# Edges coded as minus one and minus zero, read in place by TensorE, and put back by POOL

**Profile.** The page is one execution under the profiler, slowest core; times in us unless marked ns, Lnnn a source line. Parts: engine busy times, 40 slices in busy tenths (PEclk is TensorE's granted clock), DMA queues, the critical chain, the costliest instruction groups (busy, mean ns, idle before and its releaser), DMA issues.

```text
span 1587.5 us, 25248 instructions
## 1 busy us (share of the span) xinstructions
PE 1332.1 (84%) x9769; PEld 953.7 (60%) x9769; DVE 1092.8 (69%) x3226; ACT 437.8 (28%) x833; POOL 50.2 (3%) x75
## 2 busy tenths in 40 slices
PE   0016088888889899999899999799999996899996
PEld 0015077777777688888644444355555555788885
DVE  5988489999999444545343444247777668999996
ACT  0054555555553222222212122122222221001010
POOL 3000000000000000000000000000000000000000
PEclk9998599999999899999999999899999997999998
DMA  7127876667666211111321111400000012111110
GB/s 226 48 74 158 180 255 213 218 210 232 222 211 221 75 50 36 50 35 51 107 75 41 40 41 38 135 14 14 14 14 18 14 37 97 41 41 32 37 41 25
DMA packets 125065, 145.89 MB, mean 92 GB/s; under 512 B 19296, under 2 KB 84880, under 8 KB 122768
## 3 DMA queue, kind: packets, MB, share of 16 engines
q1 hardware_dynamic: 100272, 135.74, 27.1%
q10 hardware_dynamic: 24672, 8.52, 2.7%
HBM read 112.47 MB, written 31.75 MB: 91 GB/s over the span
## 4 chain that ended last, share of the span: by engine, by line
issue 83%; DVE 14%; PE 1%; POOL 1%; POOLq 0%; DMA 0%; ACT 0%; DVEq 0%; SPq 0%
DVE GH L742 4%; PE ps L1563 1%; DVE GH L751 1%; DVE GH L746 1%; DVE AT L748 1%; DVE GH L730 1%; DVE T L782 1%; POOL AT L510 1%; DVE AT L548 0%; DVE WA L1086 0%; DVE WA L1089 0%; DVE ST L1094 0%; DVE GH L1000 0%; POOL MV L518 0%; DMA F1R<-f 0%
## 5 line engine op out<-in xcount | busy, mean ns | idle before, releaser
L1563 PE MATMUL ps<-R,GH 128*128 128x264 f16 x6144 | 740.2, 280 | 15.8 <-DMA R<-rb_s 4.2
L1563 PEld LDWEIGHTS ps<-R,GH 128*128 128x128 fp8e4 x6144 | 603.8, 99 | 118.4 <-issue 7.7
L1622 PE MATMUL ps<-R,GH 128*128 128x512 f16 x2048 | 460.9, 381 | 16.8 <-DVE GH L864 9.1
L1622 PEld LDWEIGHTS ps<-R,GH 128*128 128x128 fp8e4 x2048 | 200.9, 98 | 248.0 <-issue 19.7
L1540 PE MATMUL ps<-IDB,STG 128*128 128x128 bf16 x1024 | 91.1, 229 | 188.0 <-ACT AT L1335 112.5
L1348 ACT ACTIVATE EV<-ps 128x264 f32<-128x264 f32 (+1 forms) x256 | 100.2, 436 | 406.5 <-PE ps L1563 185.8
L1540 PEld LDWEIGHTS ps<-IDB,STG 128*128 128x128 bf16 x1024 | 69.5, 102 | 207.6 <-ACT AT L1335 115.4
L1335 ACT ACTIVATE AT<-ps 128x1024 uint8<-128x1024 bf16 x128 | 130.4, 1022 | 129.8 <-PE ps L1540 129.7
L690 DVE TENSOR_SCALAR GH<-F1R,F2N 128x256 uint8<-128x256 f32 x512 | 148.1, 347 | 10.2 <-ACT AT L1335 10.2
L782 DVE SCALAR_TENSOR_TENSOR T<-EV 128x512 f32<-128x512 f32 x80 | 55.0, 688 | 49.7 <-ACT EV L1348 49.1
L1472 ACT ACTIVATE GH<-ps,COL 128x256 f32<-128x256 f32 x96 | 43.2, 501 | 152.5 <-PE ps L1663 152.5
(11 more groups left out here) (201 smaller groups left out, 924.8 us busy)
## 6 DMA issues: line engine op xcount, KB each, us to landing
STG<-in_adj_dram SPq DMA_DIRECT2D x256, 256.0 KB, 3.6
r_s<-AT ACTq DMA_DIRECT2D x4, 2048.0 KB, 14.6
R<-r_s SPq DMA_DIRECT2D x8, 1024.0 KB, 5.1
rb_s<-ST SPq DMA_DIRECT2D x16, 264.0 KB, 3.5
R<-rb_s SPq DMA_DIRECT2D x4, 1056.0 KB, 4.9
R<-r_s SPq DMA_DIRECT2D x4, 1056.0 KB, 8.2
F1R<-f SPq DMA_DIRECT2D x32, 128.0 KB, 3.3
r_s<-ST SPq DMA_DIRECT2D x32, 128.0 KB, 1.8
```

What stands on the lines that cost most here:

```text
L1563: ins = pe.matmul(ps[b][:, 0:RH], GHf[:, par, g, o:o + D], R3[:, jb, g * RH:(g + 1) * RH], start=jb == 0, stop=jb == T - 1, skip_group_che ...
L1622: ins = pe.matmul(ps[2 * (1 - par) + it][:], GHf[:, par, 0, o:o + D], R5[:, jb, :], start=jb == 0, stop=jb == T - 1)
```

**Starting point.**

| what | value |
|---|---|
| time of the profiled execution | 1589.81 us |
| span in the profile | 1587.5 us |
| granted clock of TensorE, mean | 0.957 |
| TensorE busy | 1332.1 us (84%) |
| VectorE busy | 1092.8 us (69%) |
| ScalarE busy | 437.8 us (28%) |
| POOL busy | 50.2 us (3%) |
| pass matmuls, 264 columns (L1563) | 6144, 280 ns mean |
| pass matmuls, 512 columns (L1622) | 2048, 381 ns mean |

**Computes.**

```python
def L0(x, h0, a, temp, adj):
    e = leaky_relu(x @ a[:F] + (x @ a[F:]).T, 0.2)
    U = softmax(where(adj > 0, e, NEG_INF), axis=1)
    prop_u = U @ x
    ...
    pu = U @ feat
    ...
def L1(h, adj): ...          # new_adj @ (tanh(h @ W_proj + b_proj) @ W_gcn)
def L2(x1, x2, adj): ...     # adj @ x1 and adj @ x2, three dense layers each, merged
def L3(input1, input2, adj): # like L0: masked softmax over leaky_relu(e1 + e2), @ input2
    ...
h = relu(layernorm(x)); x = x + L0(h, ...)
h = relu(layernorm(x)); x = x + L1(h, ...)
h = relu(layernorm(x)); x = x + L2(h, ...)
h = relu(layernorm(x)); x = x + L3(h, ...)
```

**Change tried.** An edge is stored as 0xB8 (minus one in fp8) instead of 0x38. The compare now gives 0x7F or 0x80, and an and in place leaves 0x38 (one) or 0x80 (minus zero) in `AT`, which TensorE reads directly as the second mask's weights. Only the mask of the positive edges is taken out into `GH`, by a shift and an and. Behind the second pass POOL sets every nonzero byte back to 0xB8, and passes "1" and "2" read `AT` in place, with a scale of -1 on eviction. ScalarE's eviction of the next strip's first half moves into the middle of `project`.

```diff
-FP8_ONE = 0x38
+EDGE = 0xB8
+SPLIT = 0x7F
-TAKE_0 = ((0x40, 0.5), (0x20, 8.0))
-TAKE_A = (0x18, 16.0)
-TAKE_3 = ((0x20, 8.0), (0x10, 32.0))
+POSITIVE = (1, 0x40)
+MASK_SCALES = (0.5, 1.0)
...
-            rstd("b")
+            def rstd(phase, after=lambda s: None):
+                for s in range(S):
                     pool.wait_ge(sm("var_" + phase), s + 1)
                     pool.tensor_tensor(MV[:, :, 3], MV[:, :, 2], col(MH).broadcast_to([128, 2]),
                                        ALU.pow).then_inc(sm("rstd_" + phase), 1)
+                    after(s)
+            def restore(s):
+                pool.wait_ge(sm("prod_b"), 2 * s + 2)
+                for ch in range(CH):
+                    at = AT[:, s * SB + ch * CB:s * SB + (ch + 1) * CB]
+                    pool.tensor_scalar(at, at, 0.0, float(EDGE), ALU.is_gt, ALU.mult).then_inc(sm("restored"), 1)
+            rstd("b", restore)
...
-                        ins = ts(GH[:, par, 0, jb * SW:(jb + 1) * SW], F1R[:, par, :], F2N[:, 0, jb:jb + 1],
-                                 float(FP8_ONE), ALU.is_gt, ALU.mult)
-                        if ch > 0 and jb % 8 == 2:
-                            code_edges(s, par, ch - 1)
-                        if ch > 0 and jb % 8 == 5:
-                            other_edges(s, par, ch - 1)
+                        ins = compare(GH[:, par, 1, jb * SW:(jb + 1) * SW], par, 0, jb)
+                        if ch > 0 and jb % 8 == 2:
+                            take_positive(s, par, ch - 1)
                     ins.then_inc(sm("v_mask"), 1)
-                    mask_edges(s, par, ch)
+                    dve.wait_ge(sm("v_mask"), s * 8 + (2 * ch + 1))
+                    code_edges(s, ch, gh_chunk(par, 1, ch))
...
-                tt(g0, g0, at_chunk(s, ch), ALU.bitwise_and).then_inc(sm("v_mask"), 1)
-                stt(at, gh_chunk(par, 0, ch), 2, at, ALU.logical_shift_left, ALU.bitwise_xor).then_inc(sm("coded_0"), 1)
-                ts(gh_chunk(par, 1, ch), at_chunk(s, ch), every(TAKE_0[1][0]), None, ALU.bitwise_and).then_inc(sm("masks_ready"), 1)
+            def compare(dst, par, layer, jb):
+                return ts(dst, F1R[:, par, :], F2N[:, layer, jb:jb + 1], float(SPLIT), ALU.is_gt, ALU.add)
+            def code_edges(s, ch, split):
+                at = at_chunk(s, ch)
+                tt(at, at, split, ALU.bitwise_and).then_inc(sm("v_mask"), 1)
+            def positive(s, par, ch):
+                return ts(gh_chunk(par, 0, ch), at_chunk(s, ch), POSITIVE[0], every(POSITIVE[1]),
+                          ALU.logical_shift_right, ALU.bitwise_and)
...
-                    for g in range(2):
-                        ins = ts(gh_chunk(par, g, ch), at_chunk(s, ch), every(take[g][0]), None, ALU.bitwise_and)
-                    ins.then_inc(sm("masks_ready"), 1)
+                    positive(s, par, ch).then_inc(sm("masks_ready"), 1)
...
-            def copy_strip(phase, s, par):
-                ...
...
+                scales = (-1.0,) if phase in "12" else MASK_SCALES
...
-                            ins = pe.matmul(ps[b][:, 0:RH], GHf[:, par, g, o:o + D], R3[:, jb, g * RH:(g + 1) * RH],
+                            left = ATf[:, s * SB + o:s * SB + o + D] if g else GHf[:, par, 0, o:o + D]
+                            ins = pe.matmul(ps[b][:, 0:RH], left, R3[:, jb, g * RH:(g + 1) * RH],
...
-                pe.wait_ge(sm("copy_" + phase), s + 1)
+                pe.wait_ge(sm("restored"), 4 * s + 4)
...
-                        ins = pe.matmul(ps[2 * (1 - par) + it][:], GHf[:, par, 0, o:o + D], R5[:, jb, :],
+                        ins = pe.matmul(ps[2 * (1 - par) + it][:], ATf[:, s * SB + o:s * SB + o + D], R5[:, jb, :],
```

More of the change, by code:

```diff
@@ L31 @@
 CODED = 2
-P2, P3 = 3 * CODED, 3 * (CH - CODED)
+P2, P3 = 2 * CODED, 2 * (CH - CODED)
 M0, M2 = 8 * S, (8 + P2) * S
-FP8_ONE = 0x38
+EDGE = 0xB8
+SPLIT = 0x7F
 every = lambda byte: byte * 0x01010101
-TAKE_0 = ((0x40, 0.5), (0x20, 8.0))
-TAKE_A = (0x18, 16.0)
-TAKE_3 = ((0x20, 8.0), (0x10, 32.0))
+POSITIVE = (1, 0x40)
+MASK_SCALES = (0.5, 1.0)
 EXP_BITS = 0x7F800000
@@ L61 @@
 prod_b ev_b ev_free_b xin_b xin_free_b x1_ready x1_stored r1_ready r1_stored var_b rstd_b norm_b hb_b ht_ps ht_sb pj_ps h2_sb g_ps hi_b
- rows3_in w8_in w8_ps w8t_ready copy_1 prod_1 ev_1 ev_free_1 xin_1 xb_ready xb_stored ay_ready ay_stored
+ rows3_in w8_in w8_ps w8t_ready restored prod_1 ev_1 ev_free_1 xin_1 xb_ready xb_stored ay_ready ay_stored
 r2_ready r2_stored var_1 rstd_1 norm_1 hi_1
- copy_2 prod_2 ev_2 ev_free_2 xin_2 xin_free_2 net_ps0 net_sb0 net_ps1 net_sb1 net_ps2 net_sb2 net_ps3 net_sb3 net_ps4
+ prod_2 ev_2 ev_free_2 xin_2 xin_free_2 net_ps0 net_sb0 net_ps1 net_sb1 net_ps2 net_sb2 net_ps3 net_sb3 net_ps4
 xc_ready xc_stored var_2 rstd_2 norm_2 hb_2 u3_wanted u3_made f1_done f1_ps f1b_stored
@@ L67 @@
 v_pro v_mask v_a v_b v_1 v_2 v_3 a_pro a_b a_1 g_pro
-coded_0 cleaned diag_made f1_row_ps f1_row bad_rows bad_any flag_ready g_rows g_weights g_turned g_copied g_added g_ax g_x v_g v_tiles
+diag_made f1_row_ps f1_row bad_rows bad_any flag_ready g_rows g_weights g_turned g_copied g_added g_ax g_x v_g v_tiles
 """
@@ L147, in build @@
         (MX0, MX3, AMY, AMX, AMG, SY, SX, SG, ISY, ISX, ISG, C0, C1, C2, C3, K2, BP, TG, KE1, KE2,
-         NM0, NM3, BIAS0) = range(23)
+         NM0, NM3, TINY) = range(23)
         B6 = 24
@@ L153, in build @@
         GHf = GH[:].bitcast(FP8)
-        GH16 = GH[:].bitcast(mybir.dt.uint16)
+        ATf = AT[:].bitcast(FP8)
         GHI = GH[:].bitcast(I32)
@@ L500, in _ @@
             g.did(pool.memset(COL[:, MH:MH + 1], -0.5))
+            g.did(pool.memset(COL[:, TINY:TINY + 1], TH))
             for w in (0, RH):
@@ L513, in _ @@
             pool.partition_all_reduce(COL[:, 0:5], SM[:, 0:5], 128, bass.bass_isa.ReduceOp.max).then_inc(sm("maxima_all"), 1)
-            def rstd(phase):
-                def body(s, par, k):
+            def rstd(phase, after=lambda s: None):
+                for s in range(S):
                     pool.wait_ge(sm("var_" + phase), s + 1)
@@ L519, in body @@
                                        ALU.pow).then_inc(sm("rstd_" + phase), 1)
-                with pool.Fori(0, S) as s:
-                    body(s, 0, 0)
-            rstd("b")
+                    after(s)
[5 more added lines that the diff above has]
+            rstd("b", restore)
             rstd("1")
@@ L684, in make_masks @@
                         dve.wait_ge(sm(f"f1_in{par}"), (k + 1) * 16)
-                        if not (s < 2):
-                            dve.wait_ge(sm("prod_a"), 2 * (s - 1))
                     dve.wait_ge(sm("at_ready"), s * 8 + (2 * ch + 2))
                     for jb in range(8 * ch, 8 * ch + 8):
-                        ins = ts(GH[:, par, 0, jb * SW:(jb + 1) * SW], F1R[:, par, :], F2N[:, 0, jb:jb + 1],
-                                 float(FP8_ONE), ALU.is_gt, ALU.mult)
+                        ins = compare(GH[:, par, 1, jb * SW:(jb + 1) * SW], par, 0, jb)
@@ L698, in make_masks @@
                 if CH - 1 in chunks:
-                    code_edges(s, par, CH - 1)
-                    other_edges(s, par, CH - 1)
-            at_chunk = lambda s, ch: AT[:, bass.ds(s * SB + ch * CB, CB)].bitcast(I32)
+                    take_positive(s, par, CH - 1)
+            at_chunk = lambda s, ch: AT[:, s * SB + ch * CB:s * SB + (ch + 1) * CB].bitcast(I32)
             gh_chunk = lambda par, g, ch: GHI[:, par, g, ch * (CB // 4):(ch + 1) * (CB // 4)]
-            def mask_edges(s, par, ch):
-                g0 = gh_chunk(par, 0, ch)
-                dve.wait_ge(sm("v_mask"), s * 8 + (2 * ch + 1))
-                tt(g0, g0, at_chunk(s, ch), ALU.bitwise_and).then_inc(sm("v_mask"), 1)
@@ L711, in code_edges @@
-            def code_edges(s, par, ch):
-                at = at_chunk(s, ch)
-                dve.wait_ge(sm("v_mask"), s * 8 + (2 * ch + 2))
-                stt(at, gh_chunk(par, 0, ch), 2, at, ALU.logical_shift_left, ALU.bitwise_xor).then_inc(sm("coded_0"), 1)
-            def other_edges(s, par, ch):
-                dve.wait_ge(sm("coded_0"), s * 4 + (ch + 1))
-                ts(gh_chunk(par, 1, ch), at_chunk(s, ch), every(TAKE_0[1][0]), None, ALU.bitwise_and).then_inc(sm("masks_ready"), 1)
@@ L722, in take_masks @@
-            def take_masks(s, par, chunks, take, coded, used):
-                dve.wait_ge(sm(coded[0]), coded[1])
+            def compare(dst, par, layer, jb):
+                return ts(dst, F1R[:, par, :], F2N[:, layer, jb:jb + 1], float(SPLIT), ALU.is_gt, ALU.add)
+            def code_edges(s, ch, split):
+                at = at_chunk(s, ch)
+                tt(at, at, split, ALU.bitwise_and).then_inc(sm("v_mask"), 1)
+            def positive(s, par, ch):
+                return ts(gh_chunk(par, 0, ch), at_chunk(s, ch), POSITIVE[0], every(POSITIVE[1]),
+                          ALU.logical_shift_right, ALU.bitwise_and)
@@ L726, in take_masks, with take_positive @@
```

(57 more changed lines are left out.)

**Effect.** New time over old: 1.144, so slower.

The changed kernel took 1817.4 us (median of 4 runs, 1816.1 to 1819.3) against 1588.2 us: 1.144 times the time, with a 95% interval of 1.142 to 1.146, or 229 us more. The profiled execution has a span of 1815.4 us, against 1587.5.

The account below looks back on a forecast made before the run. VectorE was taken to pace the first pass, TensorE the second, with POOL's restoring off the path. Gains of 28 + 3 (first pass) + 6 (fifth) made about 35 us, so 1553 us, 1532 to 1586 eight times in ten.

Parts of the forecast that it names:

- a chunk takes 1.9 us and a strip 7.5 ... Off the path, then.: Second pass: POOL's restoring, priced at its memset's rate, takes 7.5 us a strip, inside the strip's 14.5, so costs nothing.
- the chance of slower (0.14): Whole kernel: the prediction gave 0.14 to a slower end, against 0.82 for faster and 0.04 for within 0.2%.
- the forecast's 14.5 us a strip: Second pass: the time a strip was taken to last, from 177 matmuls per 20 us.
- The rival that was named: Second pass: restoring takes 18 us a strip, delaying the next rstd; 3.5 us a strip, 56 us, ending about 1609; slower 0.14.
- The first pass was forecast to gain 28 us: First pass: one 686 ns xor per chunk leaves VectorE, gaining some 2 us a strip, about 28 us over 14 strips.
- 3 at its start: Start of the first pass: a further gain of perhaps 3 us.
- VectorE's masks had been in the way: First pass: VectorE sets the pace; the queue fetching the next matrix rows waits 35.6 us in 12 waits for its masks.
- TensorE then becomes the limit: First pass: with VectorE down to about 17.4 us a strip, TensorE limits it at about 19.6 us.
- The fifth pass was forecast to gain 6 us at its start: Fifth pass, first 80 us: VectorE saves the xors and one of each two 423 ns masks, some 6 us.
- the dropped copies buy almost nothing: Passes three and four: dropping the two copies adds no gain to the sum, as TensorE is mostly full there.
- The forecast's reason for the passes' starts: Starts of passes three and four: the last strip's stored result, not the copy, ends the wait; no gain counted.

**Why the prediction was wrong.**

The forecast was 1553 us, a gain of 35; the kernel took 1817.4, a loss of 229.

**The main cause.** In the second pass POOL puts the edges back with 64 compares of 2048 bytes per partition, and one takes 7.19 us, so a strip needs 28.7 us of POOL where the pass had 15.6 us per strip before. Until it is through, the next strip's `rstd` cannot run and VectorE cannot finish the work that leads up to it; TensorE waits 239.6 us for the normalised strips, and the second pass from its first to its last `rstd` went from 234.0 to 505.0 us. With VectorE putting the edges back instead (1.22 us for the same compare) and all else of the change kept, the kernel took 1562.6 us against 1590.8 before.

**The step that failed: "a chunk takes 1.9 us and a strip 7.5 ... Off the path, then."** The rate was taken from a memset of 1056 float16 elements, 968 ns. A memset reads nothing, and its type is not uint8; the compare that reads and writes bytes ran at 3.5 ns an element where the memset had 0.92, so the term was 3.8 times too small (7.19 against 1.9 us), and 28.7 us of restoring a strip is on the path. The trace before held no POOL operation that reads and writes a large tile, and that gap should have widened the range and the chance of slower (0.14) by much more. The margin was only a factor of two in any case: the step of the pass, 15.6 us between starts of `rstd`, is 3.9 us a chunk (the forecast's 14.5 us a strip, 128 of 177 matmuls per 20 us, left out the small products between the masked ones).

**The rival that was named was the right one, with too small a price.** It said that POOL's compare runs at half the memset's rate or worse, or that VectorE holds POOL up, so that a strip's restoring takes 18 us, and that the next `rstd` stands behind it: 1609 us. The order is shown: with powers that hold POOL 28.8 us a strip but move hardly any data, and VectorE restoring, a strip of the pass took 29.4 us and the kernel 1754.2 us. The price was short in two ways. The restoring takes 28.7 us, not 18; VectorE does not hold it up, for it took 7.08 to 7.24 us a chunk in all 64 cases. And it does more than queue: the hold goes the other way, VectorE's operations are stretched while it runs, a two-element one from 0.16 to 4.45 us, a 512-element mask from 0.42 to a mean of 4.57 us, so that the strip's sums begin only when the restoring ends, 4.4 us of POOL's idling per strip. By the measured numbers, the order gives 15 x (29.4 - 15.6) = 207 us over the 15 steps of the second pass and the idling 15 x 4.4 = 66, together 273 us, where the pass lost 271.

**What the hold is worth by itself.** With nothing queued behind POOL's restoring (the inverse roots of two norms left out, a constant written by VectorE in their place) the second pass did not get faster: a strip took 37.6 us and the kernel 1896.4 us, although POOL then waited 9.2 us per strip for TensorE. The restoring had moved to where VectorE works on the norm, and held just those operations. The operation that writes the constant took 7.03 us of this; without it a strip would still be about 30 us, an estimate (37.6 less 7.0). So taking `rstd` away from POOL would not have saved the change.

**What was right.** The first pass was forecast to gain 28 us, by some 2 us for each of 14 strips, and 3 at its start: the first `rstd` of the second pass came 31.2 us earlier. Nearly all of this came by strips: a strip of the first pass took 22.1 us before (the forecast had read 21.6) and 20.0 after, while the first strip's result came only 0.6 us earlier. VectorE's masks had been in the way, as forecast: from 220 to 500 us the waits of SyncE's queue for them fell from 35.6 to 7.2 us, though its waits for VectorE's results rose (2.4 to 7.7 us, 220 to 460 us). That TensorE then becomes the limit is not shown: of a strip's 20.0 us it is busy for 18.5 and VectorE for 18.4 (220 to 460 us). The fifth pass was forecast to gain 6 us at its start, and from the last `rstd` of the fourth pass to the end the kernel gained 9.8.

**A small term that was wrong.** That the dropped copies buy almost nothing holds within the third and the fourth pass (13.8 and 18.2 us a strip, before and after). The forecast's reason for the passes' starts, that a stored result and not the copy ends the wait there, fails at the fourth: TensorE waited 9.1 us for VectorE's copy before, and 3.4 us for the stored rows after, and the way from the last `rstd` of the third pass to the first of the fourth became about 5.5 us shorter. The way from the second pass into the third became 3.5 us longer, with POOL still restoring, so only 2.1 us show across the third pass.

**What remains of the gain.** In the changed kernel these parts make 43 us. With VectorE restoring 28 us remain, because its second pass takes 249.4 us where the kernel before took 234.0. A strip there takes 16.2 us and not 15.6, and TensorE waits 9.1 us in 14 waits (520 to 760 us) for the normalised strip. VectorE's two restoring operations stand just ahead of the strip's norm and start it 0.7 us after its input is ready, which is about the difference. With POOL's short float32 operations a strip takes 16.0 us, and there a two-element operation of the norm is 0.4 us longer.

**What stays open.** The change also moved a ScalarE eviction in that chain. The two differences are accounted for without it, but no run moved it alone. Why POOL needs 3.5 ns for a uint8 element, and whether the kind of operation has a part in it, was not tried.

**What to carry to other kernels.**

Price work that goes to an idle engine by a row of that engine with the same operation, type and reads; where the trace has none, take the gap into the range instead of the nearest row. Then ask what stands behind the new work in that engine's order, and which other engine it holds while it runs: here either was enough to double a pass, so mending one alone would not have saved the change. Of the two homes that were tried for the work, VectorE, the engine that the change was to relieve, was the cheaper, at another time: four compares of 1.22 us a strip, in stretches where it was half idle.

**What the runs showed of the hardware.**

- POOL's compare and multiply in place on 128x2048 uint8 took 7.19 us, and two products in place over the same bytes as 128x512 float32 took 0.74 us, 9.7 times less; VectorE's compare on the uint8 took 1.22 us.
- While POOL streamed bytes, VectorE's operations ended with one of POOL's or 4.5 to 5.0 us into one: an operation with one tensor input took up to 7.03 us for two elements, ones with two inputs took 4.3 to 4.9 us (one of them 0.16 us without the restoring). Powers of 24 and 43 elements kept POOL busy for 4.15 and 7.2 us each and held nothing (0.18 to 0.21 us for the two-element operation, 0.36 us for a mask).
- POOL itself did not slow under this: the restoring took 7.08 to 7.24 us in all 64 cases, also behind the second pass (1000 to 1050 us), where VectorE was busy for 20.9 of 50 us.
- The Trainium skill, "SBUF — State Buffer", section "Who interferes with whom", has the pair of ports held for the whole instruction. For VectorE's one-input operations this case agrees (a wait to POOL's end, 7.03 us); its two-input ones ended 4.5 to 5.0 us into a POOL operation of about 7.15 us, and the small powers show no hold at all.
